# One-core DLRM tower: first embedding tables issued from ScalarE in two transfers, the wait for the constants moved, a one-hot ring of six

## Chip, cores, metric

One core of a Trainium2 chip runs the kernel. The metric is the device time of one execution in microseconds. All data is float32, the batch is 512.

## What is computed

The core looks up 32 embedding rows per sample (64 numbers each), lets every one of the 496 pairs of fields meet through its own 64 x 64 matrix, and sends the 496 results with 16 dense numbers through three layers.

```python
e = jnp.stack([tbl_0[ids[:, 0]], tbl_1[ids[:, 1]], ...], axis=1)      # 512 x 32 x 64
row, col = np.triu_indices(32, k=1)
z = jnp.einsum('bni,oni,bno->bn', e[:, row], kernel, e[:, col])       # 512 x 496
h = jnp.concatenate([z, dense_ctx], axis=1)
h = jnp.maximum(h @ W_top1 + b_top1, 0.0)                             # 512
h = jnp.maximum(h @ W_top2 + b_top2, 0.0)                             # 256
y = h @ W_top3                                                        # 1
```

Six of the 32 tables have 1000 rows, the others 1250 to 125000.

## The kernel before

**Fields and pairs.** The 32 fields are put into 16 pairs; e_pair[:, q, :] holds pair q with the 64 numbers of its two fields on 128 partitions and the batch of 512 along the row. Pairs 0 to 2 are made of the six tables with 1000 rows, by a product with one-hot columns (look_up, L410). The 26 other fields are gathered by GpSimd, 128 rows of one table by one indirect DMA (L302, 104 of them, four for a field, eight for a pair), and turned by transposes on TensorE (L407). ScalarE copies each finished pair from PSUM to e_pair (L324).

**The start.** SyncE issues idx (the ids for the gathers), ids_in_rows and id_spread (six rows each) and row_numbers. It then waits for idx and issues the six tables, with the constants (the identity for the transposes, and the selectors for the sums at L432) behind the second table, and the couples' weights k_sb after that (L286; the first four of them wait for one-hots 1, 5, 9 and 13). A table of 1000 rows lies as 125 partitions x 8 chunks x 64. TensorE runs WARM = 2 matmuls on zeros (L452), waits until VectorE has cast ids and id_spread (L361, L363), and spreads each of the six rows of ids over 125 partitions (L456). ScalarE copies them to SBUF (L317), and VectorE compares them with the row numbers: 48 one-hots of 125 x 512 (L356), two for each of eight chunks of three pairs. They go through a ring of OH_RING = 16 slots in e_quad. A semaphore onehot_used tells VectorE which chunks TensorE has read. Before the loop over k TensorE waits for the constants (L458), once for the whole program.

**The body.** NC = 128 couples follow on TensorE, each two matmuls into one of three PSUM slots (L474), multiplied by VectorE (L389) into prod, summed by selectors in bursts (L432). Within them stand the transposes of later pairs, by the table TRANSPOSE_AFTER. In the last part quads of 32 numbers of four fields are used: e_quad is then filled by SyncE from e_pair (L272), from e_done 3 on, and GpSimd adds two products (L311). The tower's layers end the program (L489, L493, L517, L524).

**Names.** half is the ring of second products; before the quads its slots hold the six tables. ids_ps are the six banks of t_ps. tr_ps and z_ps take the look-ups and transposes.

Of the kernel before, what the change touches and what calls it, by code (L numbers as in the profile page):

```python
# [11 lines left out]
P = 128  # L12
BATCH, FIELDS, EMBED = 512, 32, 64
# [7 lines left out]
ONEHOT_FIELDS = [4, 7, 8, 16, 25, 29]  # L21
ONEHOT_AT = [0, 1, 2]
ONEHOTS = len(ONEHOT_FIELDS)
TABLE_ROWS, ROW_CHUNKS = 1000, 8
TABLE_P = TABLE_ROWS // ROW_CHUNKS
OH_RING = 2 * ROW_CHUNKS
WARM = 2


GATHERED_FIELDS = [f for f in range(FIELDS) if f not in ONEHOT_FIELDS]  # L30
# [17 lines left out]
QUADS = PAIRS // 2 - 1  # L48
# [106 lines left out]
def tower(nc, ids, ids_in_rows, id_spread, row_number, tables, kernel_t, consts, w1, wd, dense_t, b1, w2, b2, w3, y):  # L155
    ctx = ExitStack()
    with ctx:
        def sb(name, shape, dt=F32):
            return ctx.enter_context(nc.sbuf_tensor(name, shape, dt))
# [24 lines left out]
        b2_sb = sb("b2_sb", [P, HID2 // P])  # L184

        table = half[0:TABLE_P, 0:ONEHOTS // 2].rearrange("p r (n k e) -> p (r n) k e", n=2, k=ROW_CHUNKS)
        e_quad = sb("e_quad", [P, OH_RING, BATCH])
        onehot = e_quad[0:TABLE_P]


        ids_row = prod[0:ONEHOTS, P_RING - 5, 0:BATCH].bitcast(I32)
# [54 lines left out]

        upper, lower = slice(0, 64), slice(64, 128)

        def wait_for_addition(engine, d):
            engine.wait_ge(added, 2 * (d + 1))  # L250

        @block.sync
        def _(sp):
            sp.dma_start(idx[:], ids).then_inc(ids_arrived, 16)
            sp.dma_start(ids_row, ids_in_rows).then_inc(ids_row_arrived, 16)
            sp.dma_start(spread_raw, id_spread).then_inc(spread_arrived, 16)
            sp.dma_start(row_numbers[:], row_number).then_inc(numbers_arrived, 16)

            sp.wait_ge(ids_arrived, 16)
            for j, f in enumerate(ONEHOT_FIELDS):  # L260
                sp.dma_start(table[:, j], tables[f].rearrange("(p k) e -> p k e", p=TABLE_P)).then_inc(  # L261
                    table_arrived[j // 2], 16)
                if j == 1:
                    sp.dma_start(const[:], consts).then_inc(const_arrived, 16)
            def build_quad(n):


                sp.wait_ge(e_done, max(2 * n + 2, ONEHOT_AT[-1] + 1))
                for i in range(4):
                    for h in range(2):  # L270
                        rows_in = slice(64 * (i % 2) + 32 * h, 64 * (i % 2) + 32 * h + 32)
                        sp.dma_start(e_quad[32 * i:32 * i + 32, 2 * n + h, :],  # L272
                                     e_pair[rows_in, 2 * n + i // 2, :]).then_inc(quad_built[n], 16)

            built = 0
            for g in range(K_GROUPS):
                while g >= K_RING and built < QUADS and FIRST_OF[2 * built + 1] <= K_GROUP * (g - K_RING + 1):
                    build_quad(built)
                    built += 1
                if g < K_EARLY:  # L280

                    sp.wait_ge(onehot_done, 2 * ROW_CHUNKS // K_EARLY * g + 1)
                if g >= K_RING:
                    sp.wait_ge(t_done, K_GROUP * (g - K_RING + 1))
                ring = K_GROUP * (g % K_RING)
                sp.dma_start(k_sb[:, ring:ring + K_GROUP, :],  # L286
                             kernel_t[:, K_GROUP * g:K_GROUP * (g + 1), :]).then_inc(k_arrived[g], 16)
                if g == WEIGHTS_AT:
                    for dst, src in ((w1_sb, w1), (wd_sb, wd), (w2_sb, w2), (w3_sb, w3), (b1_sb, b1),
                                     (b2_sb, b2), (dense_sb, dense_t)):  # L290
                        sp.dma_start(dst[:], src).then_inc(weights_arrived, 16)
            sp.wait_ge(y_done, 1)
            sp.dma_start(y, y_sb).then_inc(y_stored, 16)
            sp.wait_ge(y_stored, 16)
# [17 lines left out]

        @block.scalar
        def _(act):
            for j in range(ONEHOTS):
                act.wait_ge(ids_spread, j + 1)
                nc.scalar.copy(ids_sb[:, j, :], ids_ps[j][0:TABLE_P, :]).then_inc(ids_copied, 1)  # L317

            def embed(q):
                if q in ONEHOT_AT:  # L320
                    act.wait_ge(onehot_used, ROW_CHUNKS * (ONEHOT_AT.index(q) + 1))
                else:
                    act.wait_ge(transposed, GATHERED_AT.index(q) + 1)
                nc.scalar.copy(e_pair[:, q, :], e_ps(q)).then_inc(e_done, 1)  # L324

            def evacuate(c):
                act.wait_ge(summed, max(g for g in range(NG) if GROUPS[g][2] == c) + 1)
                nc.scalar.copy(z_sb[:, c, :], z_ps[:]).then_inc(z_done, 1)  # L328

            for k in range(-1, NC):  # L330
                for q in TRANSPOSE_AFTER.get(k, ()):
                    embed(q)
                if k in COMPLETE_AFTER:
                    evacuate(COMPLETE_AFTER[k])
            evacuate(CHUNKS - 1)

            for m in range(0, HID1 // P, 2):
                act.wait_ge(h1_ready, m + 1)
                nc.scalar.activation(h1_sb[:, m, :], h1_ps[m], ACT.Relu, bias=b1_sb[:, m:m + 1]).then_inc(
                    h1_act[m], 1)  # L340
            act.wait_ge(h2_ready, 1)
            nc.scalar.activation(h2_sb[:, 0, :], h2_ps[0], ACT.Relu, bias=b2_sb[:, 0:1]).then_inc(h2_act[0], 1)
            act.wait_ge(y_ready, 1)
            nc.scalar.copy(y_sb, z_ps[0:1, :]).then_inc(y_done, 1)
# [57 lines left out]
        def _(pe):  # L402
            def transpose(q):
                g = GATHERED_AT.index(q)
                pe.wait_ge(rows_arrived[g], 2 * 16 * NB)
                for t in range(NB):
                    last = nc.tensor.transpose(e_ps(q)[:, P * t:P * t + P], rows[:, g, t, :], identity)  # L407
                last.then_inc(transposed, 1)

            def look_up(q):  # L410

                i = ONEHOT_AT.index(q)
                pe.wait_ge(table_arrived[i], 2 * 16)
                for k in range(ROW_CHUNKS):
                    pe.wait_ge(onehot_done, 2 * (ROW_CHUNKS * i + k + 1))
                    for side, half in enumerate((upper, lower)):
                        n = 2 * (ROW_CHUNKS * i + k) + side
                        last = nc.tensor.matmul(  # L418
                            e_ps(q)[half], table[:, 2 * i + side, k, :],
                            onehot[:, n % OH_RING, :], start=(k == 0), stop=(k == ROW_CHUNKS - 1))  # L420
                    last.then_inc(onehot_used, 1)
# [33 lines left out]
            for j in range(ONEHOTS):  # L455
                nc.tensor.matmul(ids_ps[j][0:TABLE_P, :], spread[:, TABLE_P * j:TABLE_P * (j + 1)], ids_float[:],  # L456
                                 start=True, stop=True).then_inc(ids_spread, 1)
            pe.wait_ge(const_arrived, 16)  # L458
            for k in range(-1, NC):
                if k >= 0:  # L460
                    q, kind, _, _ = COUPLES[k]
# [140 lines left out]
```

## Time and profile before

| | us |
|---|---|
| median of 3 runs | 242.89 (242.40 to 243.16) |
| the profiled execution, own time | 241.95 |
| its span | 240.1 |
| TensorE busy in the span | 231.7 (96%) |
| VectorE busy | 171.0 (71%) |
| GpSimd busy | 169.4 (71%) |
| ScalarE busy | 18.7 (8%) |

The profiled execution's own time is 1.85 us longer than its span, which goes from its first to its last instruction. PE is TensorE, PEld its weight loads, DVE VectorE, ACT ScalarE, POOL GpSimd, SP SyncE, and SPq the queue on which SyncE issues DMAs. Times in rows are from the span's start. One float32 matmul of 512 columns stands in the records as two, so a look-up of 16 matmuls has 32 records; the two matmuls of a chunk write different halves of the output and run beside each other.

### The profile page before, as it was taken

The numbers are of one execution on the slowest core, as the hardware profiler recorded it, in microseconds if no ns is written. First come the engines' busy times: TensorE is split into PE (matmuls) and PEld (weight loads), VectorE is DVE, ScalarE is ACT, GpSimd is POOL, SyncE is SP. The second block draws the span as 40 slices with busy tenths as digits, with TensorE's granted clock in tenths as the row PEclk, the third lists the DMA queues.
The fourth block names the chain that finished last, engine by engine and source line by source line (L and its number), as shares of the span: only waits on it lengthen the run. The fifth ranks groups of instructions, "written<-read, shape, count | busy, mean of one in ns | idle before, by whom it ended". The sixth has DMA issues, their size and how long they took to land.

```text
span 240.1 us, 2851 instructions
## 1 busy us (share of the span) xinstructions
PE 231.7 (96%) x1138; PEld 79.9 (33%) x1138; DVE 171.0 (71%) x182; ACT 18.7 (8%) x31; POOL 169.4 (71%) x134
## 2 busy tenths in 40 slices
PE   7799999888989999999999999999999999999996
PEld 3333342333333333333333333323323323233341
DVE  2899439668668787878878878998998898920011
ACT  2500010000000010000000100000001000000121
POOL 4799777777777777777777767898959888940000
PEclk9999999999999999999999999999999999999999
DMA  2794125525115233422397130440200000000000
GB/s 63 170 272 150 60 55 131 154 63 166 28 36 154 81 103 101 126 66 76 108 361 189 29 117 0 141 121 1 90 0 0 3 0 0 0 0 3 0 0 0
DMA packets 10565, 19.32 MB, mean 80 GB/s; under 512 B 3645, under 2 KB 3901, under 8 KB 10424
## 3 DMA queue, kind: packets, MB, share of 16 engines
q1 hardware_dynamic: 7224, 15.72, 21.8%
q0 software_dynamic: 3328, 3.41, 6.5%
q8 instruction: 9, 0.15, 0.2%
q14 instruction: 4, 0.03, 0.0%
HBM read 15.45 MB, written 0.00 MB: 64 GB/s over the span
## 4 chain that ended last, share of the span: by engine, by line
PE 93%; DMA 3%; ACT 1%; issue 1%; DVE 1%; SPq 0%; DVEq 0%
PE t_ps L474 51%; PE z_ps L432 20%; PE tr_ps L418 7%; PE t_ps L489 4%; PE tr_ps L407 3%; PE t_ps L517 3%; PE z_ps L418 3%; DMA const<-consts 3%; PE tr_ps L489 2%; ACT e_pair L324 1%; PE z_ps L524 1%; DMA idx<-ids 1%; DVE half L389 1%; PE tr_ps L493 0%; SPq L261 0%
## 5 line engine op out<-in xcount | busy, mean ns | idle before, releaser
L302 POOL DMA_INDIRECT rows<-table,idx x104 | 108.5, 1043 | 33.8 <-issue 31.4
L474 PE MATMUL t_ps<-e_pair,k_sb 64*128 64x512 f32 x512 | 125.6, 614 | 3.1 <-ACT e_pair L324 2.7
L389 DVE TENSOR_TENSOR prod<-t_ps,e_pair 128x1024 f32<-128x1024 f32 x76 | 88.6, 1218 | 31.5 <-PE t_ps L474 29.6
L474 PEld LDWEIGHTS t_ps<-e_pair,k_sb 64*128 64x128 f32 x512 | 44.2, 186 | 77.1 <-issue 32.5
L311 POOL TENSOR_TENSOR prod<-prod,half 128x1024 f32<-128x1024 f32 x26 | 60.7, 2367 | 9.6 <-DVE half L389 9.6
L432 PE MATMUL z_ps<-prod,const 128*32 128x512 f32 x408 | 49.0, 598 | 0.0
L389 DVE TENSOR_TENSOR half<-t_ps,e_quad 128x1024 f32<-128x1024 f32 x26 | 30.6, 1216 | 3.9 <-PE t_ps L474 3.8
L389 DVE TENSOR_TENSOR prod<-t_ps,e_quad 128x1024 f32<-128x1024 f32 x26 | 30.5, 1215 | 1.7 <-PE t_ps L474 1.7
L432 PEld LDWEIGHTS z_ps<-prod,const 128*32 128x32 f32 x408 | 10.7, 109 | 33.9 <-issue 23.7
L356 DVE TENSOR_SCALAR e_quad<-prod,row_numbers 125x512 f32<-125x512 f32 x48 | 19.3, 484 | 3.3 <-ACT prod L317 3.3
L324 ACT COPY e_pair<-tr_ps 128x512 f32<-128x512 f32 x14 | 8.2, 587 | 122.8 <-PE tr_ps L407 106.9
L418 PE MATMUL tr_ps<-e_quad,half 125*64 125x512 f32 x64 | 16.0, 658 | 1.6 <-DMA const<-consts 1.6
L395 DVE TENSOR_SCALAR rows<-t_ps,b_sb 128x512 f32<-128x512 f32 x2 | 1.5, 752 | 17.0 <-PE t_ps L489 17.0
L489 PE MATMUL t_ps<-z_sb,w_sb 128*128 128x512 f32 x24 | 10.9, 597 | 0.0
L418 PEld LDWEIGHTS tr_ps<-e_quad,half 125*64 125x64 f32 x64 | 4.9, 153 | 12.4 <-issue 7.0
L407 PEld LDWEIGHTS tr_ps<-const,rows 128*128 128x128 f32 x48 | 5.0, 141 | 9.1 <-issue 9.1
L407 PE MATMUL tr_ps<-const,rows 128*128 128x128 f32 x48 | 7.9, 287 | 0.0
L328 ACT COPY z_sb<-z_ps 128x512 f32<-128x512 f32 x4 | 2.3, 586 | 70.0 <-PE z_ps L432 70.0
L418 PE MATMUL z_ps<-e_quad,half 125*64 125x512 f32 x32 | 7.0, 592 | 0.0
L517 PE MATMUL t_ps<-rows,w_sb 128*128 128x512 f32 x16 | 7.0, 592 | 0.0
L489 PEld LDWEIGHTS t_ps<-z_sb,w_sb 128*128 128x128 f32 x24 | 4.5, 190 | 6.1 <-issue 6.1
L452 PE MATMUL tr_ps<-prod 128*128 128x512 f32 x4 | 3.8, 1101 | 1.5 <-DVE prod L359 1.5
(30 smaller groups left out, 33.4 us busy)
## 6 DMA issues: line engine op xcount, KB each, us to landing
k_sb<-kernel_t SPq DMA_DIRECT2D x16, 512.0 KB, 3.7
e_quad<-e_pair SPq DMA_DIRECT2D x56, 64.0 KB, 2.0
rows<-table,idx POOLq DMA_INDIRECT x104, 2.4
half<-table SPq DMA_DIRECT2D x6, 250.0 KB
w_sb<-w SPq DMA_DIRECT2D x1, 1024.0 KB
w_sb<-w SPq DMA_DIRECT2D x1, 512.0 KB
dense_sb<-dense_t SPq DMA_DIRECT2D x1, 256.0 KB
const<-consts SPq DMA_DIRECT2D x1, 125.0 KB, 6.4
```

Of the source, the lines that this page charges most:

```text
L302: nc.gpsimd.indirect_dma_start(out=rows[:, i // 2, t, EMBED * (i % 2):EMBED * (i % 2 + 1)], out_offset=None, in_=tables[f], in_offset=bass ...
L311: nc.gpsimd.tensor_tensor(to, to, of, ALU.add).then_inc(added, 1)
L324: nc.scalar.copy(e_pair[:, q, :], e_ps(q)).then_inc(e_done, 1)
L356: nc.vector.tensor_scalar(onehot[:, n % OH_RING, :], ids_sb[:, 2 * i + side, :], row_numbers[:, k:k + 1], None, ALU.is_equal).then_inc(one ...
L389: nc.vector.tensor_tensor(ring[:, home(k)].rearrange("p (n b) -> p n b", n=2), t_ps[:, k % T_RING], meets, ALU.mult).then_inc(prod_done, 1)
L407: last = nc.tensor.transpose(e_ps(q)[:, P * t:P * t + P], rows[:, g, t, :], identity)
L418: last = nc.tensor.matmul(e_ps(q)[half], table[:, 2 * i + side, k, :], onehot[:, n % OH_RING, :], start=(k == 0), stop=(k == ROW_CHUNKS - 1))
L432: last = nc.tensor.matmul(z_ps[32 * s:32 * s + 32, :], select, prod[:, slot, bank * BATCH:(bank + 1) * BATCH], start=(row == 0), stop=(row ...
L452: nc.tensor.matmul(tr_ps[:].rearrange("p t b -> p (t b)"), warm[:, 0:P], warm[:, 0:BATCH], start=True, stop=True)
L474: last = nc.tensor.matmul(t_ps[:, k % T_RING, bank, :], k_sb[side, k % (K_RING * K_GROUP), :], e_pair[side, pair, :], start=True, stop=True)
L489: return nc.tensor.matmul(h1_ps[m], w1_sb[:, c, cols], z_sb[:, c, :], start=start, stop=stop)
L517: last = nc.tensor.matmul(h2_ps[m], w2_sb[:, c, m * P:(m + 1) * P], h1_sb[:, c, :], start=(c == 0), stop=(c == HID1 // P - 1))
```

## The change

It has five parts. WARM goes from 2 to 1. A table goes in two transfers, of 112 and of 13 of its 125 partitions (load_table), so a pair of tables counts 4 x 16 instead of 2 x 16 on its semaphore. Tables 0 and 1 are issued by ScalarE at its very start, with no wait; SyncE issues the other four behind idx, with the constants after the second of these. TensorE waits for the constants ahead of the first transposes (pair 3, g = 0) and no longer before the look-ups. The ring of one-hots has 6 slots for 16, and e_quad 14 slots in all (2 * QUADS) for 16.

```diff
@@ -23,8 +23,11 @@
 ONEHOTS = len(ONEHOT_FIELDS)
 TABLE_ROWS, ROW_CHUNKS = 1000, 8
 TABLE_P = TABLE_ROWS // ROW_CHUNKS
-OH_RING = 2 * ROW_CHUNKS
-WARM = 2
+
+TABLE_PARTS = (slice(0, 112), slice(112, TABLE_P))
+
+OH_RING = 6
+WARM = 1
 
 
 GATHERED_FIELDS = [f for f in range(FIELDS) if f not in ONEHOT_FIELDS]
@@ -184,8 +187,8 @@
         b2_sb = sb("b2_sb", [P, HID2 // P])
 
         table = half[0:TABLE_P, 0:ONEHOTS // 2].rearrange("p r (n k e) -> p (r n) k e", n=2, k=ROW_CHUNKS)
-        e_quad = sb("e_quad", [P, OH_RING, BATCH])
-        onehot = e_quad[0:TABLE_P]
+        e_quad = sb("e_quad", [P, 2 * QUADS, BATCH])
+        onehot = e_quad[0:TABLE_P, 0:OH_RING]
 
 
         ids_row = prod[0:ONEHOTS, P_RING - 5, 0:BATCH].bitcast(I32)
@@ -246,6 +249,11 @@
 
         upper, lower = slice(0, 64), slice(64, 128)
 
+        def load_table(engine, j):
+            rows_of = tables[ONEHOT_FIELDS[j]].rearrange("(p k) e -> p k e", p=TABLE_P)
+            for part in TABLE_PARTS:
+                engine.dma_start(table[part, j], rows_of[part]).then_inc(table_arrived[j // 2], 16)
+
         def wait_for_addition(engine, d):
             engine.wait_ge(added, 2 * (d + 1))
 
@@ -257,10 +265,9 @@
             sp.dma_start(row_numbers[:], row_number).then_inc(numbers_arrived, 16)
 
             sp.wait_ge(ids_arrived, 16)
-            for j, f in enumerate(ONEHOT_FIELDS):
-                sp.dma_start(table[:, j], tables[f].rearrange("(p k) e -> p k e", p=TABLE_P)).then_inc(
-                    table_arrived[j // 2], 16)
-                if j == 1:
+            for j in range(2, ONEHOTS):
+                load_table(sp, j)
+                if j == 3:
                     sp.dma_start(const[:], consts).then_inc(const_arrived, 16)
             def build_quad(n):
 
@@ -312,6 +319,8 @@
 
         @block.scalar
         def _(act):
+            for j in range(2):
+                load_table(act, j)
             for j in range(ONEHOTS):
                 act.wait_ge(ids_spread, j + 1)
                 nc.scalar.copy(ids_sb[:, j, :], ids_ps[j][0:TABLE_P, :]).then_inc(ids_copied, 1)
@@ -402,6 +411,8 @@
         def _(pe):
             def transpose(q):
                 g = GATHERED_AT.index(q)
+                if g == 0:
+                    pe.wait_ge(const_arrived, 16)
                 pe.wait_ge(rows_arrived[g], 2 * 16 * NB)
                 for t in range(NB):
                     last = nc.tensor.transpose(e_ps(q)[:, P * t:P * t + P], rows[:, g, t, :], identity)
@@ -410,7 +421,7 @@
             def look_up(q):
 
                 i = ONEHOT_AT.index(q)
-                pe.wait_ge(table_arrived[i], 2 * 16)
+                pe.wait_ge(table_arrived[i], 4 * 16)
                 for k in range(ROW_CHUNKS):
                     pe.wait_ge(onehot_done, 2 * (ROW_CHUNKS * i + k + 1))
                     for side, half in enumerate((upper, lower)):
@@ -455,7 +466,6 @@
             for j in range(ONEHOTS):
                 nc.tensor.matmul(ids_ps[j][0:TABLE_P, :], spread[:, TABLE_P * j:TABLE_P * (j + 1)], ids_float[:],
                                  start=True, stop=True).then_inc(ids_spread, 1)
-            pe.wait_ge(const_arrived, 16)
             for k in range(-1, NC):
                 if k >= 0:
                     q, kind, _, _ = COUPLES[k]
```

On ScalarE, at the program's start, before (half<-table is a table's transfer, prod<-t_ps the copy of spread ids):

```order
L313 UNCONDITIONAL_BRANCH [waits barrier_Pool_Activation_PE_DVE_SP_release]
L317 ACT_TABLE_LOAD
L317 COPY prod<-t_ps 125x512 [waits ids_spread] x6
L324 COPY e_pair<-tr_ps 128x512 [waits onehot_used]
L324 COPY e_pair<-z_ps 128x512 [waits onehot_used]
```

and in the changed program:

```order
L320 UNCONDITIONAL_BRANCH [waits barrier_Pool_Activation_PE_DVE_SP_release]
L255 DMA half<-table 112x512
L255 DMA half<-table 13x512
L255 DMA half<-table 112x512
L255 DMA half<-table 13x512
L326 ACT_TABLE_LOAD
L326 COPY prod<-t_ps 125x512 [waits ids_spread] x6
```

Four DMA issues now stand ahead of ScalarE's table load and its copies.

On TensorE, from the start to the second chunk of the first look-up and at the first transposes, before (tr_ps<-prod is the warming, t_ps<-ids_float,spread the spreading, tr_ps<-e_quad,half a look-up):

```order
L452 MATMUL tr_ps<-prod 128x512 [waits warm_set]
L452 MATMUL tr_ps<-prod 128x512
L456 MATMUL t_ps<-ids_float,spread 125x512 [waits ids_floated]
L456 MATMUL t_ps<-ids_float,spread 125x512 x5
L418 MATMUL tr_ps<-e_quad,half 64x512 [waits onehot_done,table_arrived_0,const_arrived]
...
L407 MATMUL z_ps<-const,rows 128x128 [waits rows_arrived_0,e_done]
```

and in the changed program:

```order
L463 MATMUL tr_ps<-prod 128x512 [waits warm_set]
L467 MATMUL t_ps<-ids_float,spread 125x512 [waits ids_floated]
L467 MATMUL t_ps<-ids_float,spread 125x512 x5
L429 MATMUL tr_ps<-e_quad,half 64x512 [waits onehot_done,table_arrived_0]
...
L418 MATMUL z_ps<-const,rows 128x128 [waits rows_arrived_0,const_arrived,e_done]
```

One warming matmul is gone, and const_arrived has moved from the first look-up to the first transpose.

## Rows read from the trace of the kernel before

**Rows 1.** The page: span, busy time, granted clock, chain by engine.
```profile
span 240.1 us, 2851 instructions
...
PE 231.7 (96%) x1138; PEld 79.9 (33%) x1138; DVE 171.0 (71%) x182; ACT 18.7 (8%) x31; POOL 169.4 (71%) x134
...
PEclk9999999999999999999999999999999999999999
...
PE 93%; DMA 3%; ACT 1%; issue 1%; DVE 1%; SPq 0%; DVEq 0%
```

**Rows 2.** Groups of instructions from 34 to 211 us: busy, mean ns | idle before.
```profile
L474 PE MATMUL t_ps<-e_pair,k_sb 64*128 64x512 f32 x510 | 125.1, 613 | 3.1 <-ACT e_pair L324 2.7
```

**Rows 3.** The chain from 0 to 34 us: start us, us, what.
```profile
3.25 6.41 DMA const<-consts
9.71 8.95 PE tr_ps L418 x32
18.67 6.87 PE z_ps L418 x32
```

**Rows 4.** Timeline, start of the span: start us, us, instruction [idle before].
```profile
0.74 1.28 ACT L317 ACT_TABLE_LOAD   x1 [0.74 <-PEq L594]
...
1.46 3.78 PE L452 MATMUL tr_ps<-prod 128*128 128x512 f32 x4 [1.46 <-DVE prod L359]
...
2.57 0.64 SPq L261 DMA_DIRECT2D half<-table  x2
...
3.31 0.54 DVE L363 CAST spread<-prod 6x750 fp32r<-6x750 f32 x1
...
5.17 2.92 PE L456 MATMUL t_ps<-ids_float,spread 6*125 6x512 f32 x6
...
5.99 3.04 ACT L317 COPY prod<-t_ps 125x512 f32<-125x512 f32 x6 [3.96 <-PE t_ps L456]
...
7.17 19.32 DVE L356 TENSOR_SCALAR e_quad<-prod,row_numbers 125x512 f32<-125x512 f32 x48 [3.33 <-ACT prod L317]
...
7.69 5.08 SPq L286 DMA_DIRECT2D k_sb<-kernel_t  x4
```

**Rows 5.** Timeline of TensorE, look-ups and first transposes.
```profile
9.71 8.95 PE L418 MATMUL tr_ps<-e_quad,half 125*64 125x512 f32 x32 [1.63 <-DMA const<-consts]
18.50 7.03 PE L418 MATMUL z_ps<-e_quad,half 125*64 125x512 f32 x32
...
32.33 0.66 PE L407 MATMUL z_ps<-const,rows 128*128 128x128 f32 x4
```

**Rows 6.** Stretches of 2 us: look-ups' busy time, clock, DMA share, GB/s.
```profile
14.00:16.00 2.00, 2.00 (x12) 0.64 (x10) 1.00 1.06 268
16.00:18.00 2.00, 2.00 (x12) 0.63 (x10) 1.00 1.03 266
...
20.00:22.00 2.00, 2.00 (x12) 0.63 (x10) 1.00 0.33 131
22.00:24.00 2.00, 2.00 (x12) 0.64 (x10) 1.00 0.36 138
```

**Rows 7.** DMA issues: KB each, median us to landing; k_sb's least, median, most.
```profile
DMA to landing us min/median/max: 3.3/3.7/14.6
...
idx<-ids SPq DMA_DIRECT2D x1, 52.0 KB, 1.8
```

**Rows 8.** One-hots and look-ups by line: duration ns least/median/most, first and last start.
```profile
L356 DVE TENSOR_SCALAR e_quad<-prod,row_numbers x48: 474/482/511, 7.2 to 26.0; 125x512 f32<-125x512 f32 x48
...
L418 PEld LDWEIGHTS z_ps<-e_quad,half x32: 136/137/137, 18.1 to 24.5; 125*64 125x64 f32 x32
L418 PE MATMUL z_ps<-e_quad,half x32: 592/592/593, 18.5 to 24.9; 125*64 125x512 f32 x32
```

**Rows 9.** Timeline of GpSimd: the 8th, 9th and 48th gathers.
```profile
12.84 9.59 POOL L302 DMA_INDIRECT rows<-table,idx  x1 [0.30 <-issue]
22.73 1.28 POOL L302 DMA_INDIRECT rows<-table,idx  x1 [0.30 <-issue]
...
71.86 0.94 POOL L302 DMA_INDIRECT rows<-table,idx  x1 [0.30 <-issue]
```

**Rows 10.** Timeline of TensorE, transposes of pair 8; gathers' median us to landing.
```profile
77.24 0.66 PE L407 MATMUL tr_ps<-const,rows 128*128 128x128 f32 x4
...
rows<-table,idx POOLq DMA_INDIRECT x104, 2.4
```

## The prediction

> **What bounds the kernel now.** I read the profile's page first: TensorE is busy for 96% of a 240.1 us span and the chain that ended last is 93% TensorE [rows 1]. A second or two can be won only where TensorE stands still, or where it begins late. Then I looked for its idle time. After 34 us the products wait 3.1 us in all, mostly for ScalarE's copies of a field pair [rows 2], and the change does not touch those. So the start is what matters: the chain before 9.7 us is one transfer, const<-consts, 6.41 us from issue to landing [rows 3].
>
> The timeline of the start [rows 4] shows who is behind whom. Two warming matmuls (4 records) hold TensorE from 1.46 to 5.24 us, although the two casts that the spreading of the ids needs have ended at 3.31 + 0.54 = 3.85. The six spreading matmuls run from 5.17 to 8.09, ScalarE copies behind them, and the one-hots begin at 7.17. Their first pair is ready at 7.17 + 0.40 + 0.48 = 8.05 (19.32 / 48 = 0.40 apart, 0.48 each [rows 4, 8]). TensorE could look up at about 8.1 and starts at 9.71: 1.63 us idle, put down to the constants [rows 5]. No look-up reads the constants; they only serve the transposes at 32.33 [rows 5].
>
> The three look-ups follow each other. The first takes 8.95 us for 32 records, the second 7.03 for the same 32 [rows 5], with nothing idle ahead of it. The difference, 1.92 us, is the clock: the granted clock reads 1.00 in every row [rows 1, 6], but the pace of the passes says otherwise. At full rate 32 records step in 6.87 us, 0.215 each (512 columns at 2.4 GHz); the six spreading matmuls cost 2.92 / 6 = 0.49 us each, tail included, the pace of the 1.2 GHz level. A first look-up that is 1.92 us too long was at half rate for 2 x 1.92 = 3.84 us, so up to about 13.5. The engine had then worked for 6.6 us (1.46 to 8.09), paused 1.63, and worked 3.84.
>
> **The change, part by part.** The sum is made against the profiled execution, 241.95 us (span 240.1). The median of the three runs shown is 0.94 us above it, and I put the same saving under the median.
>
> (1) *One warming matmul for two.* Two of four records go, 1.9 us of TensorE. TensorE is then free at 1.46 + 3.78 / 2 = 3.35, before the casts end, so the spreading is held by the casts at about 3.9 instead of 5.17: 1.25 us earlier, by the cast of id_spread, which waits for its transfer.
>
> (2) *ScalarE issues tables 0 and 1 at once.* Four issues of about 0.33 us (SyncE needs 0.64 for two [rows 4]) start at 0.74, so the last leaves at about 2.1; the table load of 1.28 us behind them ends at about 3.4, and the first copy is due at 5.99 - 1.25 = 4.7. ScalarE loses nothing. The tables now share the DMA engines with ids_in_rows and id_spread, which are just what the casts wait for. Bounds for that delay: nothing (the small rows slip in between), and 3.3 - 1.8 = 1.5 us (the quickest 512 KB transfer lands after 3.3 us, the 52 KB of idx after 1.8 [rows 7]: some 500 KB in front cost the difference). I take 0.4: the two tables are issued over 1.4 us and only a part is in front of the small rows. Spreading then begins at 4.3, ends at 7.2, the one-hots begin at 6.3, their first pair is ready at 7.2. The Trainium skill speaks against this part: "DMA: Bandwidth & Descriptors", section "Issuing engines are not separate DMA queues", says that transfers started by different engines run on the same 16 DMA engines and interleave, so that a second issuer saves only its sequencer's time. By that rule the sum would keep the start and pay the upper bound, 1.5 us, and the case is rival C.
>
> (3) *Tables in two transfers, 112 and 13 rows.* In the trace the DMA engines are busy on average for 1.03 to 1.06 while tables and couples' weights run together, and then for 0.33 to 0.36 at 131 to 138 GB/s with the same kind of work outstanding [rows 6]: about a third of them has a backlog and the rest are done. The second piece is one more issue, 0.33 us on SyncE, and SyncE has room (it reaches k_sb at 7.69 now, and that is needed at 32.9). When do tables 0 and 1 land? 500 KB from 2.1 us on, at the 3.3 to 3.7 us of the 512 KB transfers [rows 7]: at 5.4 to 5.8, before 7.2. So the tables do not take over the wait. By the Trainium skill, "DMA: Bandwidth & Descriptors", section "Why a DMA increments its semaphore by 16 and not by 1", a transfer uses the largest number of engines up to 16 that divides its rows: 5 for 125 rows, 16 for 112, 13 for 13. The trace agrees, since 5 of 16 is 0.31 against the 0.33 shown.
>
> (4) *The constants are waited for at the first transposes.* The idle 1.63 us goes. With (1) to (3), look-ups start when both spreading and the first pair are through, plus one weight load of 0.14 [rows 8]: at **7.3 us instead of 9.71, 2.4 us earlier**. The constants now leave SyncE at about 4.2 and, even at 6.4 us, are there some 20 us before the transposes.
>
> (5) *A ring of six one-hots.* VectorE may be three chunks (of 8 per table) ahead, no more. At full rate a chunk takes TensorE 6.87 / 8 = 0.86 us, so the ring turns in 2.58. One turn needs: two one-hots 0.88, weight load 0.14, matmul 0.59 [rows 8], and three hand-offs of about 0.1 each (copy to one-hot: 5.99 + about 1.1 against 7.17 [rows 4]): 1.9 us. It fits with 0.7 to spare, and at half rate more so. I cost it at nothing. What was hidden by the long ring was nothing: the one-hots ended at 26.5 and the look-ups at 32.3.
>
> (6) *Clock.* The look-ups begin earlier behind the same kind of work; I keep the 3.84 us at half rate, cost 1.92 as before. Ends: no half-rate passes at all (1.9 us more gained), or full rate only at 13.5 as now (6.2 us slow, cost 3.1, 1.2 us of the gain lost).
>
> (7) *Behind the look-ups.* Everything shifts by 2.4 us if the gathers can follow. GpSimd's eighth gather shows 9.59 us, 12.84 to 22.43 [rows 9], while the loaded third of the DMA engines worked off the tables. Even if that stall stayed, the 48th gather is issued at 71.86 and lands 2.4 later, 74.3; pair 8's transposes need it at 77.24 [rows 9, 10], 3.0 us of slack, the smallest of those I worked out, against 2.4 of shift. If the stall goes with the backlog, the slack grows. Cost nothing.
>
> **Sum:** 241.95 - 2.4 = 239.5 for a profiled run; for the median 242.89 - 2.4 = **240.5**. What a measurement can tell from no change is 0.3%, 0.73 us: faster means below 242.16.
>
> **Rivals.** A, the forecast, 240.5, chance 0.47.
> B, the clock rises where it rises now, at 13.5: 242.89 - 1.2 = 241.7. For it: 6.6 us of earlier work did not raise it. Against: the clock may follow the look-ups' own start. Chance 0.2.
> C, contention: the tables delay ids_in_rows and id_spread by the full 1.5 us, so the look-ups start at 8.4 (gain 1.3) and the clock costs a part more: 241.6 to 242.4, say 242.0. Against it: both are small and are issued within 1.9 us of the start. Chance 0.13, half of it within 0.3%.
> D, the clock rises sooner, since the pause of 1.63 us is gone: up to 1.9 more, 238.6 at best, 239.4 in the middle. VectorE would then have to deliver from 6.3 on, 48 x 0.40 = 19.3, to 25.6, against look-ups that end at 27.9: it can. Chance 0.12.
> E, **slower**: the ring of six starves TensorE. It decides when a turn takes over 2.58 us instead of the 1.9 worked out, for instance if a release and a wait cost 0.3 each instead of 0.1, or one-hots slow down. At 3.3 us a turn every chunk takes 1.1 instead of 0.86, over some 20 chunks 4.8 us against the 2.4 won: 245.3; the break-even is 0.98 us a chunk, 2.9 a turn. Against it: VectorE, held by a ring of 16 at the end, already runs 48 one-hots in 19.32 without gaps. Chance 0.03.
> F, the change does not do what it says: the tables, not the constants, were what TensorE really waited for (they stand ahead on the same queue), and the split tables land no sooner than now. Then only the ordering changes and the time is 242.5. Against it is the landing worked out in (3). Chance 0.05.
>
> **Numbers.** 240.5, range 238.9 to 242.2: it takes A, B, D and half of C, and the 0.7 us by which runs of one kernel differ. Faster: A, B, D and half of C, 0.85; same: the other half of C, most of F, 0.11; slower: E and a remainder, 0.04.
>
> **What would show it.** In the profile after: one warming matmul of two records; spreading at 3.9 to 4.5; the first look-up at about 7.3 with nothing before it put down to const; look-ups ending at about 30.0 instead of 32.4; first look-up of 32 records at 8.9 us again (B: over 10; D: about 7); the eighth gather near 1 us; a DMA share without the stretch at 0.33; one-hots with gaps, ending within 2 us of the look-ups. From the first product to the end, the length as before, 207.2 us. Wrong: a gap in TensorE's look-ups put down to VectorE (E), casts later than 4.5 (C), or a wait of a look-up for a table (F).

## The result, and the profile after

The changed kernel takes **240.59 us** (median of 4 runs, 240.29 to 240.82) against 242.64 for the kernel before in the same comparison (242.23 to 243.16): ratio 0.9914, 95% interval 0.9888 to 0.9940. That is 2.05 us less; the forecast was 240.5, or 2.4 less. The two profiled executions lie closer together: 240.82 against 241.95, 1.13 less. The one of before was quicker than all four timed runs of its kernel, that of after equals the slowest of its own, and single executions differ by this much, as the section on the prediction tells. Here and below, medians are over all runs, while the ratios leave out runs more than 1.5% above the quickest of their kernel (4 of 13 in x1, 2 of 6 in x3, at most one of before) and are not quotients of the medians.

The page of the changed kernel gives span, busy times and the chain by engine:

```profile
span 239.0 us, 2853 instructions
...
PE 230.7 (97%) x1136; PEld 79.9 (33%) x1136; DVE 172.5 (72%) x182; ACT 18.7 (8%) x31; POOL 162.5 (68%) x134
...
PE 95%; ACT 1%; DMA 1%; DVE 1%; issue 1%; SPq 0%; DVEq 0%
```

The DMA share of the chain has gone from 3% to 1% [rows 1], and GpSimd is busy for 162.5 us instead of 169.4. The chain from 0 to 34 us of the changed kernel (start us, us, what) answers to [rows 3]:

```profile
1.21 2.71 DMA prod<-ids_in_rows
...
3.94 0.41 DVE ids_float L370
4.36 0.53 DVE spread L372
...
4.94 2.92 PE t_ps L467 x6
...
7.97 9.55 PE tr_ps L429 x32
17.52 6.87 PE z_ps L429 x32
```

The constants are out of the chain, and no transfer but a small one is left in it: ids_in_rows, 12 KB, which now needs 2.71 us to land. The first cast waited for it until 3.94, so the second cast ends at 4.34 + 0.54 = 4.88 (its row is in the timelines below), not at 3.85 [rows 4]. Spreading starts at 4.94 instead of 5.17, a mere 0.23 sooner although a warming matmul is gone. The look-ups follow it without a gap at 7.97, 1.74 us sooner than at 9.71. The first takes 9.55 us instead of 8.95 [rows 5], which gives 0.60 back. 1.74 - 0.60 = 1.14 is the whole difference of the two profiled executions: from the first product to the end of the span it is 240.1 - 32.91 = 207.2 us before and 239.0 - 31.77 = 207.2 after.

The timelines of ScalarE and its queue, VectorE, and GpSimd (the 7th to 9th gathers) in the changed kernel:

```profile
0.74 1.93 ACTq L255 DMA_DIRECT2D half<-table  x4
2.70 1.28 ACT L326 ACT_TABLE_LOAD   x1 [2.70 <-issue]
...
4.34 0.54 DVE L372 CAST spread<-prod 6x750 fp32r<-6x750 f32 x1
...
6.94 2.47 DVE L365 TENSOR_SCALAR e_quad<-prod,row_numbers 125x512 f32<-125x512 f32 x6 [2.06 <-ACT prod L326]
9.98 1.04 DVE L365 TENSOR_SCALAR e_quad<-prod,row_numbers 125x512 f32<-125x512 f32 x2 [0.57 <-PE tr_ps L429]
...
13.26 16.47 DVE L365 TENSOR_SCALAR e_quad<-prod,row_numbers 125x512 f32<-125x512 f32 x38 [0.60 <-PE tr_ps L429]
...
12.34 1.15 POOL L309 DMA_INDIRECT rows<-table,idx  x1 [0.30 <-issue]
13.79 1.17 POOL L309 DMA_INDIRECT rows<-table,idx  x1 [0.30 <-issue]
15.26 1.25 POOL L309 DMA_INDIRECT rows<-table,idx  x1 [0.30 <-issue]
```

VectorE fills its six slots and then pauses for TensorE while that is at half rate. From 13.26 us on the row reports no pause, but its one-hots are 16.47 / 38 = 0.43 us apart instead of 0.40: they follow TensorE's pace. No gather is longer than 1.28 us; the eighth, 9.59 us before [rows 9], takes 1.17. The stretches of 2 us (look-ups' PE and PEld busy, clock, DMA share, GB/s) answer to [rows 6]:

```profile
18.00:20.00 2.00, 2.00 (x12) 0.69 (x10) 1.00 0.20 49
20.00:22.00 2.00, 2.00 (x12) 0.69 (x10) 1.00 0.15 30
```

The stretch at a third of the DMA engines, 131 to 138 GB/s, is gone. From 18 to 32 us the DMA share is 0.20 or less, so the tables, the constants and the first weights are nearly all in by then.

### The profile page after: what moved, and what is told of

Read it like the earlier page. It is cut to its first block, busy times and chain, and to the rows that moved or that the text cites. A ratio compares the mean times of both kernels' runs of the same rounds, so it can differ in the third digit from the quotient of the medians.

```text
span 239.0 us, 2853 instructions
## 1 busy us (share of the span) xinstructions
PE 230.7 (97%) x1136; PEld 79.9 (33%) x1136; DVE 172.5 (72%) x182; ACT 18.7 (8%) x31; POOL 162.5 (68%) x134
## 4 chain that ended last, share of the span: by engine, by line
PE 95%; ACT 1%; DMA 1%; DVE 1%; issue 1%; SPq 0%; DVEq 0%
PE t_ps L484 51%; PE z_ps L443 20%; PE tr_ps L429 7%; PE t_ps L499 4%; PE tr_ps L418 3%; PE t_ps L527 3%; PE z_ps L429 3%; PE tr_ps L499 2%; PE t_ps L467 1%; DMA prod<-ids_in_rows 1%; ACT e_pair L333 1%; PE z_ps L534 1%; DVE half L398 1%; PE tr_ps L503 0%; PE z_ps L418 0%
## 5 line engine op out<-in xcount | busy, mean ns | idle before, releaser
L309 POOL DMA_INDIRECT rows<-table,idx x104 | 101.7, 978 | 35.1 <-issue 31.4
L365 DVE TENSOR_SCALAR e_quad<-prod,row_numbers 125x512 f32<-125x512 f32 x48 | 20.9, 503 | 3.9 <-ACT prod L326 2.1
L429 PE MATMUL tr_ps<-e_quad,half 125*64 125x512 f32 x64 | 16.6, 677 | 0.1
L404 DVE TENSOR_SCALAR rows<-t_ps,b_sb 128x512 f32<-128x512 f32 x2 | 1.5, 750 | 17.0 <-PE t_ps L499 17.0
L429 PEld LDWEIGHTS tr_ps<-e_quad,half 125*64 125x64 f32 x64 | 5.5, 155 | 10.9 <-issue 7.0
L407 DVE TENSOR_SCALAR rows<-t_ps,b_sb 128x512 f32<-128x512 f32 x1 | 0.8, 750 | 6.1 <-PE t_ps L527 6.1
```

The lines of the kernel that those rows point to most:

```text
L309: nc.gpsimd.indirect_dma_start(out=rows[:, i // 2, t, EMBED * (i % 2):EMBED * (i % 2 + 1)], out_offset=None, in_=tables[f], in_offset=bass ...
L365: nc.vector.tensor_scalar(onehot[:, n % OH_RING, :], ids_sb[:, 2 * i + side, :], row_numbers[:, k:k + 1], None, ALU.is_equal).then_inc(one ...
L429: last = nc.tensor.matmul(e_ps(q)[half], table[:, 2 * i + side, k, :], onehot[:, n % OH_RING, :], start=(k == 0), stop=(k == ROW_CHUNKS - 1))
```

## Experiments

Every time is a median; before stood at 242.59 to 242.87 in the comparisons. The last two columns come from one profiled execution of each kernel. Most of these lie within 0.8 us of their median; that of x1 took 246.56 us, that of x7 240.00, the quickest of its twelve, and that of x9 243.20.

| kernel | us | ratio to before (95%) | first look-up starts, us | it takes, us |
|---|---|---|---|---|
| changed kernel | 240.59 | 0.9914 (0.9888 to 0.9940) | 7.97 | 9.55 |
| x1 only the wait moved | 242.55 | 0.9975 (0.9954 to 0.9996) | 9.36 | 8.55 |
| x2 tables whole | 242.99 | 1.0002 (0.9978 to 1.0025) | 10.27 | 9.54 |
| x3 ring of 16 | 248.56 | 1.0151 (1.0085 to 1.0216) | 7.94 | 9.98 |
| x4 two warming matmuls | 240.06 | 0.9889 (0.9855 to 0.9923) | 8.04 | 8.78 |
| x5 all tables from SyncE | 239.23 | 0.9860 (0.9838 to 0.9882) | 7.30 | 9.36 |
| x6 ids first | 239.89 | 0.9895 (0.9868 to 0.9922) | 7.33 | 8.75 |
| x7 ids first, tables wait | 241.35 | 0.9949 (0.9929 to 0.9969) | 8.20 | 8.50 |
| x8 before, ring of 6 | 242.48 | 0.9972 (0.9947 to 0.9998) | 9.87 | 9.55 |
| x9 before, one warming | 242.28 | 0.9967 (0.9939 to 0.9995) | 9.97 | 9.96 |
| x10 as x5, no wait for idx | 239.20 | 0.9834 (0.9789 to 0.9880) | 7.10 | 9.58 |
| x11 as x5, two warming | 240.17 | 0.9868 (0.9822 to 0.9913) | 8.11 | 8.78 |
| x12 SyncE, by need | 238.94 | 0.9846 (0.9812 to 0.9879) | 6.53 | 8.98 |

**x1, the wait moved alone.**

```diff
-            pe.wait_ge(const_arrived, 16)
             for k in range(-1, NC):
```

The wait stands in transpose for g == 0, as in the change.

> The kernel before with one edit: the wait for the constants stands at the first transposes. Theory (the constants alone held the look-ups): the first look-up starts when spreading ends, at 8.1 to 8.3 us instead of 9.7, and the time falls by about 1.4, to 241.2. Rival (tables 0 and 1, ahead of the constants on the same queue, land hardly sooner): it starts at 9.0 to 9.7, the idle time is then put down to a table, and the time falls by under 0.6, to 242.1 or more.

TensorE's timeline of x1 at the first look-up:

```profile
9.36 8.55 PE L420 MATMUL tr_ps<-e_quad,half 125*64 125x512 f32 x32 [2.39 <-DMA half<-table]
```

The rival held. The idle time in front of the look-up is now put down to a table: by the two starts (9.36 here, 9.71 in the kernel before) tables 0 and 1, ahead of the constants on the same queue, land only some 0.35 us before them. The row that named the constants [rows 5] named the last of two waits, and the one behind it was almost as long. Moving this wait buys next to nothing without the tables coming sooner. The profiled execution of x1 shows something else, which belongs to x3.

**x2, each table whole again.**

```diff
-TABLE_PARTS = (slice(0, 112), slice(112, TABLE_P))
+TABLE_PARTS = (slice(0, TABLE_P),)
```

> The changed kernel with each table in one transfer of 125 rows. Theory (a third of the DMA engines carries a table of 125 rows): the DMA share goes back to about 0.33 for some us after 20 us, the gather of 9 us or more comes back, and the look-ups start later, at 8.5 to 9 instead of 8.0, held by tables 0 and 1; time 241.2 to 241.8. Rival (the issue by ScalarE at 0.74 is early enough by itself): look-ups start at 8.0 or before, time 240.6, within 0.2.

With tables 0 and 1 issued by ScalarE the split is worth 242.99 - 240.59 = 2.4 us, more than either side had expected, and by another way. Casts and first look-up in the timelines of x2, all its gathers (ns least/median/most), and a stretch of 4 us (VectorE busy, clock, DMA share, GB/s):

```profile
5.44 0.41 DVE L370 CAST ids_float<-prod 6x512 fp32r<-6x512 int32 x1 [4.04 <-DMA prod<-ids_in_rows]
6.51 0.66 DVE L372 CAST spread<-prod 6x750 fp32r<-6x750 f32 x1 [0.66 <-DMA prod<-id_spread]
...
10.27 9.54 PE L429 MATMUL tr_ps<-e_quad,half 125*64 125x512 f32 x32
...
L309 POOL DMA_INDIRECT rows<-table,idx x104: 940/944/1279, 4.5 to 136.1; - x104
...
22.00:26.00 4.00, 3.95 (x11) 1.00 0.33 100
```

It is not the tables that hold the look-ups (no wait is put down to them) but the ids: whole tables, issued at 0.74, keep ids_in_rows away until 5.44, 1.5 us more than split ones and 2.7 more than none. And the long gather does not come back: with a DMA share of 0.33 from 22 to 26 us the longest gather is 1.28 us. So the backlog of the DMA engines was not what stalled it.

**x3, a ring of sixteen.**

```diff
-OH_RING = 6
+OH_RING = 16
-        e_quad = sb("e_quad", [P, 2 * QUADS, BATCH])
+        e_quad = sb("e_quad", [P, max(2 * QUADS, OH_RING), BATCH])
```

> The changed kernel with a ring of 16 one-hots (e_quad with 16 slots). Theory (the ring of six is free, and holds VectorE back only while TensorE is at half rate): look-ups take the same time, the one-hots end at about 26.5 without gaps, the gathers show no long one, time 240.6 within 0.2. Rival (VectorE's gaps are what cured GpSimd's long gather): a gather of over 5 us appears although the tables are split; the time still within 0.3, since the gathers have slack.

All six runs took 245.43 to 249.34 us, so the other four parts of the change without the short ring make the kernel slower than before. VectorE's one-hots and the sixth gather, from the timelines of x3:

```profile
6.91 19.09 DVE L365 TENSOR_SCALAR e_quad<-prod,row_numbers 125x512 f32<-125x512 f32 x48 [2.06 <-ACT prod L326]
...
11.38 14.74 POOL L309 DMA_INDIRECT rows<-table,idx  x1 [0.30 <-issue]
```

The gather starts under the one-hots and ends at 11.38 + 14.74 = 26.12, 0.12 us after the last one-hot (6.91 + 19.09 = 26.00). The rival was right on the cause: holding VectorE to TensorE's pace cures the stall. Both theories were wrong on the price. TensorE's timeline of x3, and its stretches of 4 us (busy, granted clock, DMA share, GB/s):

```profile
50.20 0.63 PE L418 MATMUL tr_ps<-const,rows 128*128 128x128 f32 x4 [1.04 <-DMA rows<-table,idx]
...
61.95 1.09 PE L418 MATMUL tr_ps<-const,rows 128*128 128x128 f32 x4 [2.98 <-DMA rows<-table,idx]
...
75.43 0.66 PE L418 MATMUL tr_ps<-const,rows 128*128 128x128 f32 x4
```

```profile
60.00:64.00 4.00, 1.37 (x6) 0.70 0.37 122
64.00:68.00 4.00, 4.00 (x16) 0.50 0.12 25
```

Two transposes wait for rows of their pair, 1.04 and 2.98 us, and behind the second the granted clock falls to 0.50, the 1.2 GHz level: 16 records in 4 us. The same transposes in the changed kernel:

```profile
48.68 0.66 PE L418 MATMUL tr_ps<-const,rows 128*128 128x128 f32 x4
...
57.42 0.66 PE L418 MATMUL tr_ps<-const,rows 128*128 128x128 f32 x4
...
68.21 0.66 PE L418 MATMUL tr_ps<-const,rows 128*128 128x128 f32 x4
```

So x3 is behind by 1.52 us at the first of them, by 4.53 at the second and by 7.22 at the third, and it stays so: its span is 246.2 us against 239.0. Of the 7.22, 0.40 is there before the products begin (the longer first look-up), 4.13 comes with the two waits, and 2.69 behind the second wait, where the clock is low. The second wait is long for a further reason, which the chain of x3 shows: the last gather of that pair was issued at 57.65 and took 4.17 us to land, against a median of 2.5.

```profile
57.65 4.17 DMA rows<-table,idx
```

x1 shows the same picture in its profiled execution of 246.56 us: a sixth gather of 16.32 us from 9.92 on, waits of 1.19 and 2.44 us at 50 and 61 us. Three more of its 13 runs took over 246.8 us.

**x4, two warming matmuls in the changed kernel.**

```diff
-WARM = 1
+WARM = 2
```

> The changed kernel with two warming matmuls. Theory (the casts, at 4.9 now, and no longer the warming, hold the spreading): warming ends at 5.24, spreading starts 0.3 later than in the changed kernel, time 240.9. Rival 1 (the prediction's own term: one warming matmul is worth 1.25): 241.8. Rival 2 (more work ahead of the look-ups lets the clock rise sooner): the first look-up shrinks from 9.55 to 8.95 or less and the time is 240.3.

TensorE's timeline of x4, spreading and first look-up:

```profile
5.17 1.78 PE L467 MATMUL t_ps<-ids_float,spread 6*125 6x512 f32 x6
8.04 8.78 PE L429 MATMUL tr_ps<-e_quad,half 125*64 125x512 f32 x32 [1.09 <-DVE e_quad L365]
```

The look-ups begin 0.07 later, but the six spreading matmuls need 1.78 us instead of 2.92 (the pace of the full rate, behind 3.79 us of warming), and the first look-up is 0.77 shorter. Rival 2 is nearest, with a median 0.5 us under the changed kernel's; the two intervals overlap. No gain from taking the warming matmul away can be seen in the changed kernel.

**x5, all tables from SyncE.**

```diff
-            for j in range(2, ONEHOTS):
+            for j in range(ONEHOTS):
                 load_table(sp, j)
...
-            for j in range(2):
-                load_table(act, j)
```

> The changed kernel with all six tables issued by SyncE behind idx, none by ScalarE; split, ring, warming and the place of the wait as in the changed kernel. Theory (contention: tables issued at 0.74 delay the six-row transfers by 1.2 us): ids_in_rows lands at 2.75 again, the casts end at 3.85 instead of 4.88, spreading starts at 3.9. The two tables leave at 2.6 to 3.9 and land at about 6.5 to 7, so the look-ups start at 6.9 to 7.3, before the 7.97 of the changed kernel: time 239.9 to 240.2, and the issue by ScalarE is a loss. Rival (the late casts come from the launch, not from the tables): casts end at 4.9 again, look-ups at 8.0 or later, time 240.6 or more.

The timelines of x5, and from its chain the table that landed last:

```profile
2.82 0.47 DVE L368 CAST ids_float<-prod 6x512 fp32r<-6x512 int32 x1 [1.42 <-DMA prod<-ids_in_rows]
...
3.89 2.92 PE L465 MATMUL t_ps<-ids_float,spread 6*125 6x512 f32 x6 [0.37 <-DVE spread L370]
7.30 9.36 PE L427 MATMUL tr_ps<-e_quad,half 125*64 125x512 f32 x32 [0.48 <-DMA half<-table]
...
3.77 3.48 DMA half<-table
```

The theory's start of the look-ups held and the time is 1.36 us below the changed kernel, more than was expected. The early issue by ScalarE is a loss. With it the small rows are late; without it the casts start at 2.82 and the tables, split, still come by 3.77 + 3.48 = 7.25. In x1 whole tables, issued from the same queue at the same time (2.62 us there, 2.58 here), held the look-ups until 9.36; the two kernels differ also in the ring, the warming and the place of the constants, which stand behind these tables in both. How much the split is worth in time with all tables on SyncE was not measured by itself.

**x6 and x7, the order of the small rows.** In x6 SyncE issues ids_in_rows, id_spread and row_numbers ahead of idx; in x7 ScalarE also waits for ids_in_rows before its tables.

```diff
+            act.wait_ge(ids_row_arrived, 16)
             for j in range(2):
                 load_table(act, j)
```

> The changed kernel with SyncE's first four issues in another order: ids_in_rows, id_spread, row_numbers, then idx. Theory (contention on the DMA engines): ids_in_rows is issued at 0.74 beside the first table and lands before 3.0 instead of 3.9; casts end at 4.0, spreading starts at 4.1, look-ups at 7.1; idx and the gathers come 1 us later and have slack; time 239.8. Rival (what delays it is the table's transfer itself, whoever is first): it lands after 3.5 still, and the time is 240.3 or more.

> The order of the run before, and ScalarE waits for ids_in_rows before it issues tables 0 and 1. Theory: ids_in_rows lands at 2.3 and id_spread near 2.7, casts end at 3.3 to 3.5, so the warming's end at 3.55 and the casts hold spreading about equally: it starts at 3.6; ScalarE issues from 2.4 to 4.3, the tables land at about 6.5 to 7, spreading ends at 6.6: look-ups start at 6.7 to 7.1, time 239.6. Rival (then the tables hold the look-ups): start at 7.5 or later with a wait for a table, time 240.2 or more.

x6: ids_in_rows is in by 2.50, but the second cast waits another 0.78 for id_spread, to 3.70; spreading starts at 4.29 and look-ups at 7.33. The time, 239.89, is 0.7 below the changed kernel, with intervals that overlap. The theory held. x7: spreading starts at 3.48, near the 3.6 worked out, but the look-ups wait 1.80 us for the tables:

```profile
8.20 8.50 PE L430 MATMUL tr_ps<-e_quad,half 125*64 125x512 f32 x32 [1.80 <-DMA half<-table]
```

ScalarE's tables then travel beside SyncE's. The rival held, 241.35. What the median lost is not shown, though: the profiled execution took 240.00 us, 1.35 less than the median, and the other eleven have no profile.

**x8, the ring of six alone, and x9, one warming matmul alone, in the kernel before.**

```diff
-OH_RING = 2 * ROW_CHUNKS
+OH_RING = 6
```

```diff
-WARM = 2
+WARM = 1
```

> The kernel before with a ring of six one-hots and nothing else. Theory (a gather that overlaps an unbroken row of one-hots stalls until VectorE pauses; a ring of six makes VectorE pause): no gather over 2 us, although tables of 125 rows still load a third of the DMA engines; the look-ups are still held by the constants until 9.7, so the time is 242.6 within 0.3. Rival (the backlog of the DMA engines stalls the gather, as the prediction had it): a gather of 9 us or more stays.

> The kernel before with one warming matmul and nothing else. Theory (the constants hold the look-ups until 9.67 whatever comes ahead): spreading starts at 3.9 instead of 5.17, look-ups at 9.7 as before, after a pause of 2.9 instead of 1.6; VectorE starts its one-hots 1.3 sooner and the long gather stays. Time 242.7 within 0.4. Rival (the longer pause and the smaller work ahead keep the clock low for longer): the first look-up takes over 9.5 and the time is 243.2 or more.

The gathers by line (ns least/median/most, first and last start), x8 with its one-hots and a stretch of 4 us (VectorE busy, clock, DMA share, GB/s), then x9 with its one-hots and its fifth gather:

```profile
L302 POOL DMA_INDIRECT rows<-table,idx x104: 940/945/1277, 2.8 to 134.5; - x104
...
11.89 0.90 DVE L356 TENSOR_SCALAR e_quad<-prod,row_numbers 125x512 f32<-125x512 f32 x2 [2.79 <-PE tr_ps L418]
...
22.00:26.00 4.00, 3.95 (x11) 1.00 0.39 140
```

```profile
L302 POOL DMA_INDIRECT rows<-table,idx x104: 940/945/4844, 2.9 to 137.7; - x104
...
5.93 7.21 DVE L356 TENSOR_SCALAR e_quad<-prod,row_numbers 125x512 f32<-125x512 f32 x18 [2.06 <-ACT prod L317]
...
8.42 4.84 POOL L302 DMA_INDIRECT rows<-table,idx  x1 [0.30 <-issue]
```

x8 settles the stall. Tables of 125 rows as before, DMA share 0.39 from 22 to 26 us, and the longest gather is 1.28 us; VectorE paused 2.79 us behind its sixth one-hot. (In x8 e_quad has 14 slots, as in the change.) The time does not move beyond what can be told, as its theory had it. x9 shows the stall from the other side: the ring of 16 is full at 5.93 + 7.21 = 13.14, VectorE pauses, and the gather is through at 8.42 + 4.84 = 13.26, again 0.12 us after the last one-hot, this time the last before a pause. In x9 spreading starts at 3.92, the look-ups at 9.97, and the median is 0.6 us below that of before (242.28 against 242.87), at the edge of what can be told: on its own, with the constants still in the way, the prediction's term (1) is not worth 1.25 us. There the first look-up took 9.96, as the rival had it, but the median did not rise.

**x10, x11, x12, on x5.** x10 drops SyncE's wait for idx; x11 has two warming matmuls; x12 issues everything by need. The edit of x12 against the changed kernel, apart from ScalarE's two tables, which are gone as in x5:

```diff
-            sp.dma_start(idx[:], ids).then_inc(ids_arrived, 16)
...
-            sp.wait_ge(ids_arrived, 16)
-            for j in range(2, ONEHOTS):
+            for j in range(ONEHOTS):
                 load_table(sp, j)
+                if j == 1:
+                    sp.dma_start(idx[:], ids).then_inc(ids_arrived, 16)
```

> The changed kernel with all tables issued by SyncE, and without SyncE's wait for idx. Theory (tables 0 and 1, landing at 7.25, now hold the look-ups at 7.30, spreading ends at 6.81): issued 0.4 sooner they land at 6.9, look-ups start at 7.0 and the time is 238.9. Rival (the transfers of ids and idx are then delayed by the tables, as with ScalarE's issue): the casts end at 4.2 or later, look-ups start at 7.3 or later, time 239.3 or more.

> The changed kernel with all tables issued by SyncE behind idx, and two warming matmuls. Theory (the warming holds the spreading once the casts are early, the prediction's own term): spreading starts at 5.17 instead of 3.89, look-ups at 8.2 instead of 7.3, time 240.1 against 239.2 with one. Rival (the second warming matmul pays itself back by a clock that rises sooner, as two warming matmuls cost nothing in the changed kernel): 239.3 within 0.3.

> All issues by SyncE, in the order of need: ids_in_rows, id_spread, row_numbers, tables 0 and 1, idx, the other tables and the constants; ring, split, warming and the wait at the transposes as in the changed kernel. Theory (small rows first, with nothing of size beside them, then the tables): casts end at 3.4, spreading starts at 3.55 (held by the warming), the tables land by 6.4, look-ups start at 6.6 to 6.8; the gathers start at about 5 and have slack; time 238.8. Rival (the tables, issued at 2 us beside the small rows, delay id_spread and themselves): look-ups start at 7.1 or later, time 239.2 or more, or the later gathers hold the transposes of pair 8 and the time rises over 240.

x10: look-ups at 7.10, 0.2 sooner than in x5, the same time (239.20 against 239.23). The tables no longer hold them; the pair of one-hots does, and the first look-up took 9.58. x11, spreading and first look-up:

```profile
5.17 1.70 PE L465 MATMUL t_ps<-ids_float,spread 6*125 6x512 f32 x6
8.11 8.78 PE L427 MATMUL tr_ps<-e_quad,half 125*64 125x512 f32 x32 [1.25 <-DVE e_quad L363]
```

With the casts early, the second warming matmul delays spreading by what the prediction worked out, 5.17 instead of 3.89, but the look-ups only by 0.81, and the first look-up is 0.58 shorter than in x5. The profiled executions are therefore only 0.3 us apart (spans 238.4 and 238.1), the medians 0.94 (240.17 against x5; 0.97 against x10, which stood in the same comparison). The theory is nearer than the rival, but the intervals of x5, x10 and x11 overlap. x12 has the lowest median. Its TensorE timeline:

```profile
1.46 2.08 PE L461 MATMUL tr_ps<-prod 128*128 128x512 f32 x2 [1.46 <-DVE prod L366]
3.49 2.92 PE L465 MATMUL t_ps<-ids_float,spread 6*125 6x512 f32 x6
6.53 8.98 PE L427 MATMUL tr_ps<-e_quad,half 125*64 125x512 f32 x32
```

Look-ups start at 6.53, the gathers at 6.7 without a long one, and no transpose waits for them. 238.94 us against 242.59 in its comparison; x5 and x10 lie within 0.3 us of it. The interval of each of the three lies below that of the changed kernel, but the three can't be told apart.

## Why the prediction came out as it did

The time was right, 240.5 against 240.59, and the main mechanism too: the start of the look-ups moved, and the 207.2 us behind them stayed. But the sum for the profiled execution was 239.5, and 240.82 was measured, 1.3 us more: the look-ups started 0.67 us later than worked out (part 2) and the first took 0.60 longer (part 6). That the medians hide this is luck. Beside these two terms of the sum, what was said of the ring and of the stall failed.

**Part (2), the contention, was mis-sized.** It was bounded between 0 and 1.5 us and taken as 0.4; it measured 4.88 - 3.85 = 1.03. The look-ups started at 7.97 instead of 7.3. The prediction's own sign for rival C, casts later than 4.5 us, came; C had the mechanism, at 1.5 us and a start at 8.4, and the truth lies between C and the forecast. x5 undoes that issue, and the kernel is 1.36 us quicker. The argument that only a part of the tables is in front of the small rows gave too little. The Trainium skill's rule that was set against the change ("DMA: Bandwidth & Descriptors", "Issuing engines are not separate DMA queues") agrees with these runs.

**Part (1), the warming matmul.** 1.25 us were booked. With the casts at 4.88 only 0.23 was left of it, and in x4 even this is not a gain: 240.06 with two. In x11, with early casts, it is worth 0.94 by the medians and 0.3 by the profiled executions. Terms (1) and (2) compete for one moment, the start of spreading, and only the later of the two counts.

**Part (4).** The 1.63 us of idle time were really two waits, and x1 shows that the tables landed only 0.35 us ahead of the constants. The prediction kept this case as rival F; it fails because the tables come sooner, for which part (3) is enough, as x5 against x1 shows. That they land before the look-ups was right: no wait for a table in the changed kernel. No run puts the wait for the constants back into the changed kernel. In its trace they are issued at 5.54 and land 3.3 us later, so by an estimate from these two numbers the wait would have held the look-ups until 8.8, some 0.9 us longer.

**Part (3), the split,** was given no price of its own. x2 puts 2.4 us on it, as much as the whole change, with the tables issued by ScalarE. Its route there is the ids' landing.

**Part (5), the ring, costed at nothing.** As a cost this held: TensorE never waited for a one-hot for long, the ring turns in time, and rival E did not come. As a saving it failed, and it is the largest term on record: x3, the same kernel with the long ring, takes 8.0 us more. The sentence "what was hidden by the long ring was nothing" is wrong: the ring of 16 let VectorE run 48 one-hots without a pause, and a gather beside them stalled until they were over. **Part (7)** saw the stall, put it down to the backlog of the DMA engines and called it harmless. x2 and x8 (backlog, short ring: no stall), x3 (no whole tables, long ring: stall of 14.74 us) and x9 (a stall that ends with VectorE's first pause) show the unbroken one-hots of the long ring to be the cause. Harmless it was only with 9.59 us; with 14.74 it cost 245.4 to 249.3 us in x3. The slack of 3.0 us at pair 8 was computed for the stall as profiled and for a gather's median landing of 2.4 us. A single execution did not show how long either can get, and the waits of x3 came at pairs 5 and 6, before pair 8 was reached.

**Part (6), the clock.** The first look-up was to keep its 8.95 us and took 9.55. By the prediction's own working that is 2 x (9.55 - 7.05) = 5.0 us at half rate, until 13.0, so that rival B, a clock that rises at 13.5 as before, was nearer in this than the forecast. But over the thirteen profiles in the table and the one of before the first look-up takes 8.50 to 9.98, with no order by its start, so two single executions can differ by up to 1.5 us through this alone. The profiled pair shows 1.13 us where the medians show 2.05; that of before lies 0.69 under the median of its kernel, that of after 0.23 above. Part of the close hit on 240.5 is this luck.

Not settled: what decides how long the first look-up stays at half rate, why the gather of before came free at 22.43 while VectorE still worked (its one-hots show no pause there), and why 4 of x1's 13 executions took over 246.5 us and the rest under 242.7, of which only a long one has a profile. No run was made for these.

## What to carry to other kernels

When a wait is removed, look for the second one under it: a row names only the wait that ended last. Issue first what the first consumer needs, however small, and large transfers behind it; a second issuer makes large transfers come sooner at the expense of the small ones beside them. Before a buffer is called free or too long, ask which other engine lives on the pauses that it forces, and how much slack is left if that engine's stall is longer than the one execution shows.

## What the runs showed of the hardware

A gather by indirect DMA on GpSimd that starts under an unbroken row of one-source comparisons on VectorE can stand still until their end: 14.74 us in x3, 16.32 in x1, 4.84 in x9, and it ended 0.12 us after the last one-hot before VectorE's next pause or end all three times. The five gathers ahead of it in x1 and x3, under the same one-hots or before, took 0.94 to 1.32 us, and the one of before, of 9.59, came free with no pause to be seen. The Trainium skill has a rule for it, "SBUF — State Buffer", section "SBUF: two separate sides": while VectorE runs an operation that takes the port pair it shares with GpSimd, GpSimd can't write the descriptors of its DMAs. The three ends agree with it; that it is this port is not shown here. With the ring of six, 0.57 to 0.66 us of pause between the first one-hots and one-hots 0.43 us apart instead of 0.40 behind them were enough in the changed kernel; no gather took over 1.32 us in any of the ten profiles with that ring.

Six spreading matmuls behind one warming matmul took 2.92 us in all nine profiles with one. Behind two they took 1.65 to 1.80 in x1, x4, x8 and x11 and 2.92 in the kernel before. In these four the granted clock then reads 0.50, the 1.2 GHz level, from 10 to 12 us, after TensorE had paused for 1.09 to 3.29 us ahead of the look-ups.

Transfers of 125 partitions load about a third of the DMA engines (share 0.33 to 0.39 in the kernel before, x2 and x8), and small transfers issued beside a table land later: for ids_in_rows, 12 KB, the cast began at 2.82 us with no table beside it (x5), at 3.94 beside tables of 112 + 13 rows (the changed kernel) and at 5.44 beside tables of 125 (x2).
